# Attention's work of one batch laid anew over the twelve steps of an iteration

### What does this kernel compute?

```python
fwd = _ewma_scan(xt); bwd = _ewma_scan(xt[::-1])[::-1]     # carry = 0.1 * xi + 0.9 * carry, along the tokens
h = einsum('btc,dc->btd', (fwd + bwd) * 0.5, W) + b        # 256 features
h = h + attention(_layernorm(h))
h = h + ffn(_layernorm(h))                                 # 256 -> 1024 (gate, up) -> 256

def attention(x):                                          # 16 query heads, 8 key heads, head size 16
    q, k, v = (bitlinear(x, w, b) for w, b in ((wq, bq), (wk, bk), (wv, bv)))
    out = softmax(q @ k.T / 4) @ v                         # for each head, 375 x 375
    out = (out - mean) * rsqrt(var + eps) * ln_g + ln_b
    return bitlinear(out, wo, bo)

def bitlinear(x, w, b):                                    # ternary weights
    xn = x * rsqrt(mean(x * x) + eps)
    scale = 127 / max(abs(xn))                             # for each token
    return round(xn * scale) / scale @ wq.T + b
```

### What was edited?

- The heads of a finished batch are turned back (`back0`, `back1`, `back2`) in slots 3, 5 and 7, in place of 5, 6 and 7. The projections `qkv0` and `qkv1` go from slots 2 and 4 to slots 4 and 6, `shift1` from 3 to 2 and `shift0` from 18 to 16.
- The second queries (`q1T`) go from slot 16 to 20, `wo2` from 20 to 19, `a01` from 21 to 22.
- On ScalarE each tile of heads is squared right behind its centring. The work on the affine result (three squares) and the last tile of tokens stand in one group behind exponential (6, 1).
- On VectorE the forward scan comes after maximum (0, 0), the backward scan after (2, 3) in place of (1, 1). The largest value of a tile of heads now waits for that tile's affine step alone, and these are spread over steps 4 to 8.
- On GpSimd the split of the shift comes before the addition of the output bias, the first multiplication by `ln_g` before the addition of the scans, and the gain of the tokens before the heads are quantised.
- The set-up of the small weights in the first iteration is one step later.

```diff
 USES = [
     (0, "x01", PROJECT),
-    (2, "qkv0", PROJECT),
-    (3, "shift1", SCORES),
-    (4, "qkv1", PROJECT),
-    (5, "back0", OUTPUT),
-    (6, "back1", OUTPUT),
+    (2, "shift1", SCORES),
+    (3, "back0", OUTPUT),
+    (4, "qkv0", PROJECT),
+    (5, "back1", OUTPUT),
+    (6, "qkv1", PROJECT),
     (7, "back2", OUTPUT),
...
-    (16, "q1T", PROJECT),
-    (18, "shift0", MAXIMA),
-    (20, "wo2", CLOSE),
-    (21, "a01", OUTPUT),
+    (16, "shift0", MAXIMA),
+    (19, "wo2", CLOSE),
+    (20, "q1T", PROJECT),
+    (22, "a01", OUTPUT),
 ]
...
             extras = {
                 (0, 1): [(copy_heads, QUADS - 1, OUTPUT)],
-                (2, 0): [(centre_heads, 0, OUTPUT)],
-                (2, 1): [(square_heads, 0, OUTPUT)],
-                (3, 0): [(centre_heads, 1, OUTPUT)],
-                (3, 1): [(centre_heads, 2, OUTPUT), (copy_heads, 0, SCORES), (square_heads, 1, OUTPUT), (square_heads, 2, OUTPUT)],
-                (4, 0): [(centre_tokens, 0, EMBED)],
-                (5, 1): [(square_tokens, 0, EMBED), (centre_tokens, 1, EMBED)],
-                (6, 1): [(copy_heads, 1, SCORES), (square_affine, 0, OUTPUT), (square_affine, 1, OUTPUT)],
-                (7, 0): [(centre_tokens, 2, EMBED), (square_tokens, 1, EMBED)],
-                (7, 1): [(square_affine, 2, OUTPUT)],
-                (8, 1): [(square_tokens, 2, EMBED)],
-                (9, 1): [(copy_heads, 2, SCORES)],
+                (1, 1): [(centre_heads, 0, OUTPUT), (square_heads, 0, OUTPUT)],
+                (2, 1): [(centre_heads, 1, OUTPUT), (square_heads, 1, OUTPUT)],
+                (3, 1): [(centre_heads, 2, OUTPUT), (square_heads, 2, OUTPUT), (copy_heads, 0, SCORES), (centre_tokens, 0, EMBED)],
+                (5, 1): [(centre_tokens, 1, EMBED), (square_tokens, 0, EMBED)],
+                (6, 0): [(square_tokens, 1, EMBED)],
+                (6, 1): [(copy_heads, 1, SCORES), (centre_tokens, 2, EMBED), (square_tokens, 2, EMBED), (square_affine, 0, OUTPUT), (square_affine, 1, OUTPUT), (square_affine, 2, OUTPUT)],
+                (9, 0): [(copy_heads, 2, SCORES)],
             }
...
             def largest_head(t, o):
-                if t == 0:
-                    dve.wait_ge(a_affine, o * TILES + TILES)
+                dve.wait_ge(a_affine, o * TILES + t + 1)
                 largest(t, attn, u_amax, a_small[:, 6, :], u_amax_ready, o)
...
             extras = {
-                (0, 1): [(scan, 0, EMBED)],
-                (1, 1): [(scan, 1, EMBED)],
+                (0, 0): [(scan, 0, EMBED)],
+                (2, 3): [(scan, 1, EMBED)],
+                (4, 0): [(largest_token, 0, EMBED)],
                 (4, 2): [(scale_heads, 0, OUTPUT)],
-                (5, 0): [(scale_heads, 1, OUTPUT)],
-                (5, 3): [(largest_token, 0, EMBED)],
-                (6, 1): [(scale_heads, 2, OUTPUT)],
-                (6, 3): [(largest_head, 0, OUTPUT)],
-                (7, 2): [(largest_head, 1, OUTPUT)],
-                (8, 2): [(largest_head, 2, OUTPUT)],
-                (9, 0): [(head_factors, 0, OUTPUT)],
-                (9, 2): [(largest_token, 1, EMBED)],
-                (10, 1): [(largest_token, 2, EMBED)],
+                (4, 3): [(scale_heads, 1, OUTPUT)],
+                (5, 1): [(largest_head, 0, OUTPUT)],
+                (6, 0): [(scale_heads, 2, OUTPUT)],
+                (6, 2): [(largest_token, 1, EMBED)],
+                (7, 1): [(largest_head, 1, OUTPUT)],
+                (8, 1): [(largest_head, 2, OUTPUT)],
+                (9, 1): [(largest_token, 2, EMBED), (head_factors, 0, OUTPUT)],
                 (10, 2): [(token_factors, 0, EMBED)],
             }
...
-                    if isinstance(it, int) and it == -EMBED and n == 2:
+                    if isinstance(it, int) and it == -EMBED and n == 3:
                         total_small()
...
+                if live(it, SCORES):
+                    split_shift(1, s)
                 if live(it, OUTPUT):
                     add_bias(o)
-                if live(it, SCORES):
-                    split_shift(1, s)
                 if live(it, MAXIMA):
                     scale_values(m, 1 - parity)
                     split_parts(2, m)
+                if live(it, OUTPUT):
+                    multiply_norm((0,), o)
                 if live(it, EMBED):
                     add_scans(d)
                 if live(it, OUTPUT):
-                    multiply_norm((0,), o)
                     multiply_norm((1,), o)
...
                 if live(it, OUTPUT):
                     gain_of_heads(o)
-                    quantise_heads(o)
                 if live(it, EMBED):
                     gain_of_tokens(d)
+                if live(it, OUTPUT):
+                    quantise_heads(o)
```

### Where does the old version spend its time?

The page is one execution under the profiler, slowest core; times in us unless marked ns, Lnnn a source line. Parts: engine busy times, 40 slices in busy tenths (PEclk is TensorE's granted clock), DMA queues, the critical chain, the costliest instruction groups (busy, mean ns, idle before and its releaser), DMA issues. The chain is left out here.

```text
span 1676.3 us, 38490 instructions
## 1 busy us (share of the span) xinstructions
PE 1512.2 (90%) x10468; PEld 848.1 (51%) x10468; DVE 1471.0 (88%) x3625; ACT 1328.5 (79%) x2597; POOL 1105.2 (66%) x1838
## 2 busy tenths in 40 slices
PE   2689999999999999999999999999994899888986
PEld 1344545545455455555555555555442566666664
DVE  4778999999999999999999999999863799999995
ACT  2358888888888888888888888888774788888885
POOL 2555666666666666666666566666533798889885
PEclk9999999999999999999999999999997899999998
DMA  3433433333333333333433333333311011111111
GB/s 120 139 89 106 114 91 99 106 97 103 103 103 100 89 103 109 89 103 103 114 89 90 104 108 97 102 101 104 87 37 38 15 32 37 37 33 32 36 37 38
DMA packets 115024, 139.69 MB, mean 83 GB/s; under 512 B 8581, under 2 KB 101349, under 8 KB 114466
## 3 DMA queue, kind: packets, MB, share of 16 engines
q1 hardware_dynamic: 113378, 134.43, 28.3%
q10 hardware_dynamic: 1600, 4.72, 0.8%
HBM read 68.81 MB, written 70.31 MB: 83 GB/s over the span
## 5 line engine op out<-in xcount | busy, mean ns | idle before, releaser
L655 DVE TENSOR_REDUCE maxima<-maxima_ps 125x1 f32<-125x375 f32 x1536 | 791.3, 541 | 54.8 <-PE maxima_ps L431 48.1
L509 ACT ACTIVATE probs<-scores_ps 125x750 f32<-125x750 f32 x768 | 594.7, 791 | 56.9 <-PE scores_ps L448 54.2
L431 PE MATMUL maxima_ps<-k_stack,q_stack 96*125 96x375 bf16 x1536 | 547.0, 360 | 40.6 <-DVE maxima L655 26.0
L431 PEld LDWEIGHTS maxima_ps<-k_stack,q_stack 96*125 96x125 bf16 x1536 | 207.3, 136 | 431.9 <-DVE maxima L655 298.5
L448 PE MATMUL scores_ps<-q_stack,k_stack 99*125 99x375 bf16 x1536 | 376.3, 326 | 5.1 <-issue 3.4
L464 PE MATMUL heads_ps<-probs,values 125*32 125x375 f32 x3072 | 322.8, 492 | 0.4 <-ACT heads_sb L516 0.3
L448 PEld LDWEIGHTS scores_ps<-q_stack,k_stack 99*125 99x125 bf16 x1536 | 208.3, 138 | 36.3 <-ACT probs L509 9.1
L1157 PE MATMUL gate_up_ps<-f_gu,f_x_ints_t 128*125 128x512 bf16 x768 | 190.4, 385 | 3.6 <-ACT f_x_ints_t L1234 2.8
L965 POOL TENSOR_TENSOR attn<-attn,w_vec 125x256 f32<-125x256 f32 x96 | 69.8, 727 | 155.2 <-ACT square_junk L558 155.2
L1275 DVE SCALAR_TENSOR_TENSOR f_product<-gate_up_ps,f_gate_up_scale,f_silu 125x512 f32<-125x512 f32 x192 | 136.0, 747 | 11.0 <-ACT f_silu L1216 9.3
L1216 ACT ACTIVATE f_silu<-gate_up_ps,f_gate_up_scale 125x512 f32<-125x512 f32 x192 | 131.5, 685 | 11.0 <-PE gate_up_ps L1157 7.1
(11 more groups left out here) (125 smaller groups left out, 2571.4 us busy)
## 6 DMA issues: line engine op xcount, KB each, us to landing
q_stack<-q_scratch SPq DMA_DIRECT2D x64, 562.5 KB, 4.5
q_scratch<-parts SPq DMA_DIRECT2D x64, 281.2 KB, 3.0
k_stack<-k_scratch SPq DMA_DIRECT2D x64, 281.2 KB, 5.1
q_scratch<-parts SPq DMA_DIRECT2D x64, 187.5 KB, 3.5
out<-f_result SPq DMA_DIRECT2D x32, 375.0 KB
k_scratch<-parts SPq DMA_DIRECT2D x32, 281.2 KB, 3.1
x_sb<-x SPq DMA_DIRECT2D x32, 187.5 KB, 4.5
k_scratch<-parts SPq DMA_DIRECT2D x32, 187.5 KB, 3.6
```

The source lines that it names most:

```text
L431: nc.tensor.matmul(maxima_ps[0:P, u % 2, 0:T], q_stack[parity][0:ROWS, head, tile_cols(t)], k_stack[parity][0:ROWS, head // 2, :], start=T ...
L509: nc.scalar.activation(probs[:, n % TILES, 2 * k:2 * k + 2, :], scores_ps[0:P, k, :, 0:T], ACT.Exp, scale=float(D) ** -0.5).then_inc(probs ...
L655: nc.vector.tensor_reduce(maxima[:, t, head:head + 1], maxima_ps[0:P, u % 2, 0:T], axis=AX.X, op=ALU.max)\
```

### What were the times without the change?

| what | value |
|---|---|
| median of 3 runs | 1678.78 us |
| profiled execution, its own time / its span | 1678.15 us / 1676.3 us |
| TensorE matmul busy, share of the span | 1512.2 us, 90% |
| VectorE busy | 1471.0 us, 88% |
| ScalarE busy | 1328.5 us, 79% |
| GpSimd busy | 1105.2 us, 66% |
| maxima reduction (L655) | 791.3 us, 1536 of 541 ns |
| exponential (L509) | 594.7 us, 768 of 791 ns |
| forward scan (L669), from 300 to 1100 us | 21 of 999 ns |
| backward scan (L672), from 300 to 1100 us | 21 of 1567 ns |

### What was predicted before the run?

The prediction took TensorE and VectorE, tied by two PSUM buffers, as the bound; 0.5 + 0.2 + 0.2 - 0.3 - 0.2 = 0.4 us less an iteration, taken as 0.25, times 33 is 8 us: 1670 us, range 1648 to 1692.

### Did it help?

New time over old: 1.0126, so slower.

The changed kernel takes 1699.47 us (median of 4 runs, 1697.23 to 1703.37) against 1678.64 us in the runs of before beside it: a ratio of 1.0126, 95% interval 1.0107 to 1.0145. It is 20.8 us slower. The profiled execution has a span of 1698.0 us.

The account below looks back on a forecast made before the run.

Parts of the forecast that it names:

- VectorE's 6% of idle time: First stage: VectorE's idle time, about 2.2 us an iteration, can be won, plus the time its instructions are stretched by.
- the two costs that the prediction names for a slower kernel: Late stacks and ScalarE's group stall TensorE 1 us an iteration against 0.5 won; near 1695 us; slower by over 0.3%: 0.27.
- The wait for the norm's gain: VectorE's wait before its affine step, 0.5 us an iteration; heads turned back a step sooner should save most of it.
- A more even lay of the slots: VectorE's reductions wait 0.7 us an iteration for TensorE; more even slots may save 0.2 us.
- The backward scan: On VectorE it takes 1567 ns against the forward scan's 999, beside large GpSimd work; moved, it may save 0.2 us.
- The later stacks: Load of the second stacks loses its 1.2 us slack before step 6's maxima; 0.3 us may be waited for each iteration.
- ScalarE's group behind exponential (6, 1): ScalarE has 3.4 us of work there, where it was 1.7; the second score buffer hides most, 0.2 us lost.
- 33 iterations of 36.4 us: The first stage's assumed length, on which the change acts; the gain per iteration was multiplied by 33.
- TensorE and VectorE both look bound, at 97% and 94%: First stage: busy shares of the two engines, taken as tied by the two PSUM buffers of the maxima.

### Why was the prediction wrong?

The forecast was 1670 us, faster, with a range of 1648 to 1692; the kernel takes 1699.47 us, 20.8 more than before (ratio 1.0126).

The main cause is how VectorE's small work is spread over the twelve steps of an iteration. In each step TensorE makes four matmuls for maxima, and the value matmuls (0.84 us) stand between the third and the fourth. This gives the light steps a floor of about 2.6 us, in which VectorE is idle for up to 0.57 us. VectorE's extra work is nearly free where it falls into that hole, and paid where it does not. The changed layout puts 1.6 us of extra work between two maxima of step 9, which takes 3.60 us in place of 2.95, while the next two steps sit at 2.58 and 2.66 us with 0.22 and 0.58 us idle. With one reduction of the changed kernel (0.41 us, and its reciprocal) moved on to the next step, and nothing else, step 9 takes 2.94 us and the ratio falls from 1.0126 to 1.0059: 0.0067, half of the loss.

The layout of steps 0 to 3 holds another part: with it put back alone the ratio is 1.0075, 0.0051 less. One piece of this part can be read from the trace. The change lets VectorE's forward scan and GpSimd's split of the shift start at nearly the same time. In 12 of 24 iterations the scan started first, an instruction of the split took 0.91 us in place of 0.21, TensorE waited 0.52 us for the result, and step 0 took 3.71 us; in the other 12 it took 3.23. That is 0.24 us of the mean iteration's 0.73 us of loss.

Point by point:

- *"What can be won is VectorE's 6% of idle time, and the time that its instructions are stretched by."* This is the step that failed: the prediction added up what each term gives over the whole iteration, as if it were one pool, and never counted VectorE's work by step. The stretched instructions did get shorter: the durations of VectorE's instructions sum to 39.29 us in an iteration, where it was 39.93 (they overlap, so the sum is above the period). But the period rose from 37.06 to 37.79, and VectorE's idle time from 2.21 to 2.98. The iteration is twelve small pools: steps 0 to 3 lost 0.50 us, steps 4 to 8 gained 0.33, steps 9 to 11 lost 0.55. Neither of the two costs that the prediction names for a slower kernel is the one that came.
- *The wait for the norm's gain, 0.5 us saved because the heads are turned back sooner.* The wait went, 10.9 us in 22 iterations became 0.0, but not for that reason: with the heads turned back as late as before it is 0.0 too. And half of the saving was lost again. A largest value of the tokens now stands ahead of the affine steps, and VectorE waits 6.2 us in the same stretch for ScalarE to centre those tokens; idle time in step 4 fell from 0.52 to 0.28 us.
- *A more even lay of the slots, 0.2 us saved.* The sign was wrong. VectorE waited 15.8 us for maxima in 800 us and waits 22.7 us now. The lay got less even: steps ran from 2.66 to 3.58 us, and run from 2.55 to 4.07.
- *The backward scan, 0.2 us saved.* Mis-sized as work: 1567 to 988 ns is 0.58 us. It left step 1, which fell by 0.35 us, for step 2, which grew by 0.49. With the scan alone put back into step 1 the kernel took 1.0160 of the time before (the two ratios' intervals just overlap) and an iteration of the trace 0.21 us more, so in this layout the move is worth the 0.2 us of the forecast. That is luck: the scan put back took 0.99 us as well, so what its place saves is not the stretch that the prediction names.
- *The later stacks, 0.3 us lost.* The slack went, the cost did not come. The load was issued at 602.17 us and landed some 5.2 later, at 607.3, and TensorE's first maximum of step 6 stood at 607.38, where before there were 1.4 us between the two. But weight loads waited for it for 0.8 us in all of 300 to 1100 us, 0.04 us an iteration.
- *ScalarE's group behind exponential (6, 1), 0.2 us lost.* ScalarE's step 6 grew from 3.02 to 4.37 us, and its step 7 shrank from 3.21 to 2.11. VectorE has no idle time in step 6 and 0.10 in step 7, so the group was hidden.
- *33 iterations of 36.4 us.* There are 32, of 37.06 us. This changes the forecast by less than 1 us.
- *TensorE and VectorE both look bound, at 97% and 94%.* TensorE's share after the change is 96%, with a visible wait of 0.52 us for the shift in every second iteration and one of about 0.44 us in each for VectorE to take the output projection. The second did not lengthen its step: taken away, step 9 stayed at 3.60 us. With both taken away the kernel took 1.0164 of the time before, for each of the two edits gave work a place that cost more, or as much. The Trainium skill says in Perfetto Trace Analysis, section Identifying the Most-Contended Engine, that the busy share of matmuls is not a good measure of how near a kernel is to its roofline, because they are pipelined. The traces here agree: TensorE shows 97% and 96% busy at periods of 37.06 and 37.79 us, and the same 249 matmul records of an iteration sum to 35.9 us before and 36.3 after.

What stays open: whether the two parts add. Their ratios sum to 0.0118 of the 0.0126, but both were not put right in one kernel, and 0.10 of the 0.45 us that the moved reduction won lay in step 0, which the other part holds as well. Open are also what each of the other pieces of steps 0 to 3 costs; and whether a reduction is cheaper behind the third maximum than behind the second of the same step (3.37 against 3.60 us in the trace, 1.0112 against 1.0126 in time, with intervals that overlap).

### What carries over to other kernels?

Where two engines hand each other small pieces through two buffers, cost a change of order step by step, not by the sum over the iteration: a step takes its floor or its work, whichever is more, and a light step does not pay for a heavy one. Before moving work, list for each step the floor, the work of the engine that sets it and the idle time, and move work only into steps with idle time. A wait that shows in the trace is a cost only if its step would be shorter without it. Of two such waits here one left its step as long as it was, and the other made its step 0.48 us longer wherever it came; yet the edits that took them away made the kernel no faster, since the work that they moved cost something in its new place. Where iterations of one trace differ, compare them with each other: they show what a wait costs without any edit.

### What did the runs show of the hardware?

A scan on VectorE, which reads two tensors of SBUF, and work of GpSimd slow one another, and which of the two pays depends on the order in which they start. Before the change the backward scan began 0.15 us behind an addition on GpSimd and took 1.57 us in the mean; with nothing of GpSimd beside it, after the change, it takes 0.99. After the change, where the forward scan began first, it took its 1.00 us, and a GpSimd instruction on 125 x 24 elements that started 0.10 us behind it took 0.91 us in place of 0.21 and ended 0.01 us after the scan. Where that instruction started 0.02 us ahead of the scan it kept its 0.21 us, and the scan its 1.00; the next one of GpSimd, 0.37 us behind the scan's start, took 0.65 us in place of 0.23. With the backward scan put back alone the scaling of the values on GpSimd took 1.30 us in place of 0.58 and the scan kept its 0.99, whether the scaling began 0.08 us behind the scan or 0.01 ahead of it. So a lead of 0.01 or 0.02 us did not hold the scan up, one of 0.15 did. The Trainium skill says in GPSIMD Engine Reference, section Key points, that GpSimd shares its interfaces to SBUF with VectorE, with contention for VectorE's instructions that have two SBUF inputs. The traces agree, with these numbers. For a kernel this means that such a collision can be moved from one engine to the other by the order in which the two start.

The collision of the forward scan with the split of the shift makes the iteration of the changed kernel alternate between 37.5 and 38.0 us, where the one before was even (37.0 to 37.1). In the longer ones step 0 takes 3.71 us in place of 3.23. With the shift in slot 3 and the first turned heads in slot 2 it is even again, at 37.8 us.
